# Pairwise bilinear interactions: another order of the first ten pairs, and of the products of pairs four to eight

## What was changed

The walk now begins (0,1), (0,2), (0,3), (0,4), (1,2), (1,3), (2,3), (1,4), (2,4), (3,4), and from (1,4) on it is as before. The load of pair four's weights is issued ahead of field 1's, and VectorE splits them before it touches row 1. Rows 1 and 2 are split beside the products of pairs one and three, in the main loop; ScalarE waits for the bias behind its high part of row 1. Field 4's first use moves from pair seven to pair four, and so does its place in the sorted list of loads: it is now issued ahead of the weights of pairs nine and ten. For pairs four to eight, TensorE first does the four products of high parts, then the four with the low weights, then the four with the low row, each kind behind a wait of its own; before, it waited for all parts and did the three kinds in turn for each half.

```diff
--- before.py
+++ after.py
@@ -23,8 +23,9 @@
 PAIRS = [(i, j) for i in range(FIELDS) for j in range(i + 1, FIELDS)]
 HEAD_ROWS = 4
 BLOCK_ROWS = 7
-WALK = [(i, j) for i in range(HEAD_ROWS) for j in range(i + 1, HEAD_ROWS)]
-WALK += [(i, j) for j in range(HEAD_ROWS, FIELDS) for i in range(min(j, BLOCK_ROWS))]
+PSUM_SLOTS = 4
+WALK = [(0, j) for j in range(1, 1 + PSUM_SLOTS)]
+WALK += [(i, j) for j in range(2, FIELDS) for i in range(min(j, BLOCK_ROWS)) if (i, j) not in WALK]
 WALK += [(i, j) for i in range(BLOCK_ROWS, FIELDS) for j in range(i + 1, FIELDS)]
 N = len(WALK)
 OUT_INDEX = [PAIRS.index(pair) for pair in WALK]
@@ -35,7 +36,6 @@
 RAW_SLOTS = 8
 WEIGHT_SLOTS = 6
 SPLIT_SLOTS = 8
-PSUM_SLOTS = 4
 PRODUCT_SLOTS = 3
 RESULT_SLOTS = 6
 assert N % DUO == RAW_SLOTS % DUO == WEIGHT_SLOTS % DUO == 0
@@ -59,11 +59,12 @@
 SPLIT_BESIDE = [first - SPLIT_LEAD for first in FIRST_AS_ROW[:LATE_ROWS]]
 SPLIT_BESIDE += [FIRST_AS_ROW[BLOCK_ROWS] + LATE_SPLIT_EVERY * (row - LATE_ROWS)
                  for row in range(LATE_ROWS, FIELDS - 1)]
+HEAD_PAIRS = range(PSUM_SLOTS - 1, HEAD)
 VECTOR_PIECES = sum(first < SPLIT_LEAD for first, _, _ in W_PIECES)
 
 
 
-FIRST_LOADS = [(False, 1), (False, 2), (True, 1), (False, 3), (False, 4), (True, 2), (False, 5)]
+FIRST_LOADS = [(False, 1), (False, 2), (False, 3), (True, 1), (False, 4), (True, 2), (False, 5)]
 SECOND_LOADS = [(True, 3), (False, 6), (False, 7)]
 W_LOADS = [(first - 1, False, m) for m, (first, _, _) in enumerate(W_PIECES) if first >= HEAD]
 X_LOADS = [(min(FIRST_USE[j] + 1, FIRST_AS_ROW[j] - 1 if j < FIELDS - 1 else N), True, j)
@@ -252,9 +253,6 @@
             for m in w_splits(None):
                 make_w_hi(m)
                 make_w_lo(m)
-                if m == VECTOR_PIECES - 2:
-                    for row in x_splits(None):
-                        make_x_lo(row)
 
             for u, (n, halves, rows) in enumerate(UNITS):
                 _, j = WALK[n]
@@ -271,10 +269,14 @@
                 for row in x_splits(n):
                     if row >= HEAD_ROWS:
                         make_x_hi(row)
+                if n < HEAD:
+                    for row in x_splits(n):
+                        make_x_lo(row)
                 for m in w_splits(n):
                     make_w_hi(m)
-                for row in x_splits(n):
-                    make_x_lo(row)
+                if n >= HEAD:
+                    for row in x_splits(n):
+                        make_x_lo(row)
 
             for c, (n, halves, rows) in enumerate(CHUNKS):
                 u = len(UNITS) + c
@@ -336,16 +338,35 @@
 
             for u, (n, halves, rows) in enumerate(ALL_UNITS[1:], 1):
                 row = WALK[n][0]
-                if row > 0 and n == FIRST_AS_ROW[row] and halves.start == 0:
-                    pe.wait_ge(x_split, row)
-                if halves.start == 0 and W_PIECES_DONE[n] != W_PIECES_DONE[n - 1]:
-                    wait_w_split(pe, n)
+                new_row = row > 0 and n == FIRST_AS_ROW[row] and halves.start == 0
                 if u >= PSUM_SLOTS:
                     pe.wait_ge(multiplied, u - PSUM_SLOTS + 1)
-                for half in range(halves.start, halves.stop):
-                    for k in range(HALVES):
-                        done = products(u, half, k, [(w_lo, x_hi), (w_hi, x_lo), (w_hi, x_hi)],
-                                        k == 0, k == HALVES - 1)
+                if n in HEAD_PAIRS:
+
+                    pe.wait_ge(w_hi_made, W_PIECES_DONE[n])
+                    if new_row:
+                        pe.wait_ge(head_x_hi_made, row)
+                    for half in range(HALVES):
+                        for k in range(HALVES):
+                            products(u, half, k, [(w_hi, x_hi)], k == 0, False)
+                    wait_w_split(pe, n)
+                    for half in range(HALVES):
+                        for k in range(HALVES):
+                            products(u, half, k, [(w_lo, x_hi)], False, False)
+                    if new_row:
+                        pe.wait_ge(x_split, row)
+                    for half in range(HALVES):
+                        for k in range(HALVES):
+                            done = products(u, half, k, [(w_hi, x_lo)], False, k == HALVES - 1)
+                else:
+                    if new_row:
+                        pe.wait_ge(x_split, row)
+                    if halves.start == 0 and W_PIECES_DONE[n] != W_PIECES_DONE[n - 1]:
+                        wait_w_split(pe, n)
+                    for half in range(halves.start, halves.stop):
+                        for k in range(HALVES):
+                            done = products(u, half, k, [(w_lo, x_hi), (w_hi, x_lo), (w_hi, x_hi)],
+                                            k == 0, k == HALVES - 1)
                 done.then_inc(summed, 1)
 
         @block.scalar
@@ -367,14 +388,12 @@
                 act.wait_ge(first_field_loaded[k], 16)
                 nc.scalar.activation(x_hi[:, 0, k], x_raw[:, 0, k], ACT_IDENTITY).then_inc(first_x_hi_made, 1)
 
-            for row in x_splits(None):
-                make_x_hi(row)
-
-            act.wait_ge(bias_loaded, 16)
             for u, (n, halves, rows) in enumerate(UNITS):
                 for row in x_splits(n):
                     if row < HEAD_ROWS:
                         make_x_hi(row)
+                if u == 0:
+                    act.wait_ge(bias_loaded, 16)
                 act.wait_ge(multiplied, u + 1)
                 if u >= RESULT_SLOTS:
                     act.wait_ge(stored[u % RESULT_SLOTS], 16 * (u // RESULT_SLOTS))
```

## The program it belongs to

```python
row_idx, col_idx = np.triu_indices(16, k=1)
p = emb_inputs[:, row_idx]          # 4096 x 120 x 256
q = emb_inputs[:, col_idx]
out = jnp.einsum('bpe,pef->bpf', p, weight) * q + bias
```

## Baseline

| | before |
|---|---|
| time, median of 3 runs | 341.9 us (340.44 to 342.72) |
| profiled execution, its own time | 342.18 us |
| its span on the slowest core | 340.6 us (cores 338.1 to 340.6) |
| granted TensorE clock of the cores | 0.997 to 1.0 |
| TensorE (PE) busy | 332.4 us, 98% of the span |
| VectorE (DVE) busy | 212.5 us, 62% |
| ScalarE (ACT) busy | 165.7 us, 49% |
| GpSimd (POOL) busy | 148.4 us, 44% |
| memory traffic | 302 GB/s over the span |

### One profiled run, no edit

One profiled execution on the slowest core, in us unless ns is written; L12 is line 12 of the kernel. 1 busy time (PEld: TensorE's weight loads), 2 busy tenths in 40 slices (PEclk: granted clock), 3 DMA queues, 4 the chain that ended last, 5 costly groups with the idle time before them and its releaser, 6 DMA issues.

```text
span 340.6 us, 4767 instructions; the slowest of 8 cores (338.1 to 340.6 us)
## 1 busy us (share of the span) xinstructions
PE 332.4 (98%) x1465; PEld 273.1 (80%) x1465; DVE 212.5 (62%) x222; ACT 165.7 (49%) x249; POOL 148.4 (44%) x64
## 2 busy tenths in 40 slices
PE   8799999999999999999999999999999999999995
PEld 5578888888888888888888888888888888888884
DVE  3499767667555556555555656557676877667554
ACT  3156654444545544445555444455454444555443
POOL 0035563643525344353535445354536544464420
PEclk9999999999999999999999999999999999999999
DMA  6999999999999999999998999887987889877446
GB/s 187 290 335 275 310 348 318 349 293 358 304 352 308 351 326 331 340 326 354 322 350 263 380 305 341 305 302 250 327 276 279 279 286 309 300 260 299 198 185 247
DMA packets 29689, 103.20 MB, mean 303 GB/s; under 512 B 3296, under 2 KB 3936, under 8 KB 29664
## 3 DMA queue, kind: packets, MB, share of 16 engines
q1 hardware_dynamic: 29232, 102.50, 90.8%
q10 hardware_dynamic: 432, 0.39, 0.4%
HBM read 39.97 MB, written 62.91 MB: 302 GB/s over the span
## 4 chain that ended last, share of the span: by engine, by line
PE 93%; DMA 3%; DVE 1%; issue 1%; SPq 0%; ACT 0%; DVEq 0%; ACTq 0%
PE xw L313 93%; DMA x_raw<-x 3%; ACT x_hi L356 0%; DVE chunk_product L284 0%; SPq L163 0%; SPq L189 0%; DVE w_lo L227 0%; DVE product L266 0%; DVE w_hi L221 0%; DVE result L290 0%; DVE x_lo L245 0%; DVEq L289 0%; DVEq L286 0%; DVEq L288 0%; DVEq L265 0%
## 5 line engine op out<-in xcount | busy, mean ns | idle before, releaser
L382 ACT ACTIVATE result<-product,bias_sb 128x512 f32<-128x512 f32 x239 | 159.9, 717 | 160.3 <-DVE product L266 160.1
L299 POOL TENSOR_TENSOR w_lo<-w_raw,w_hi 128x1024 fp32r<-128x1024 f32 (+1 forms) x60 | 148.2, 2471 | 178.7 <-DVE w_hi L221 178.7
L266 DVE TENSOR_TENSOR product<-xw,x_raw 128x1024 f32<-128x1024 f32 (+1 forms) x121 | 146.4, 1210 | 113.4 <-ACT result L382 91.8
L313 PE MATMUL xw<-x_hi,w_lo 128*128 128x512 f32 (+1 forms) x482 | 187.2, 389 | 2.6 <-DVE w_lo L227 2.6
L313 PE MATMUL xw<-x_hi,w_hi 128*128 128x512 f32 (+1 forms) x482 | 187.3, 389 | 0.6 <-ACT x_hi L368 0.6
L313 PE MATMUL xw<-x_lo,w_hi 128*128 128x512 f32 (+1 forms) x482 | 186.9, 388 | 0.0
L313 PEld LDWEIGHTS xw<-x_hi,w_lo 128*128 128x128 f32 x482 | 90.6, 188 | 23.0 <-issue 4.4
L313 PEld LDWEIGHTS xw<-x_hi,w_hi 128*128 128x128 f32 x482 | 90.5, 188 | 19.5 <-issue 1.2
L313 PEld LDWEIGHTS xw<-x_lo,w_hi 128*128 128x128 f32 x482 | 90.4, 188 | 18.7 <-issue 0.2
L221 DVE CAST w_hi<-w_raw 128x1024 fp32r<-128x1024 f32 (+2 forms) x65 | 42.6, 656 | 5.6 <-DMA w_raw<-w_first 5.6
L245 DVE TENSOR_TENSOR x_lo<-x_raw,x_hi 128x1024 fp32r<-128x1024 f32 x14 | 18.6, 1327 | 5.5 <-ACT x_hi L356 5.4
(11 more groups left out here) (4 smaller groups left out, 0.5 us busy)
## 6 DMA issues: line engine op xcount, KB each, us to landing
out<-result SPq DMA_DIRECT2D x118, 512.0 KB, 6.8
w_raw<-weight SPq DMA_DIRECT2D x56, 512.0 KB, 8.5
x_raw<-x SPq DMA_DIRECT2D x15, 512.0 KB, 10.9
w_raw<-w_head SPq DMA_DIRECT2D x7, 256.0 KB, 11.2
out<-result SPq DMA_DIRECT2D x3, 256.0 KB, 3.0
x_raw<-x_first SPq DMA_DIRECT2D x2, 256.0 KB, 4.1
w_raw<-w_first ACTq DMA_DIRECT2D x2, 128.0 KB, 4.3
out<-result SPq DMA_DIRECT2D x1, 128.0 KB, 2.5
```

What stands on the lines that cost most here:

```text
L266: nc.vector.tensor_tensor(product[:, u % PRODUCT_SLOTS, halves, rows], xw[:, u % PSUM_SLOTS, halves, rows], x_raw[:, j, halves, rows], ALU ...
L299: nc.gpsimd.tensor_tensor(w_lo[:, split, k], w_raw[:, raw, k], w_hi[:, split, k].bitcast(F32), ALU.subtract).then_inc(w_split, 1)
L313: done = nc.tensor.matmul(xw[:, u % PSUM_SLOTS, half, rows], w[:, n % WEIGHT_SLOTS, k, f], xs[:, row, k, rows], start=start and t == 0, st ...
L382: added = nc.scalar.activation(result[:, u % RESULT_SLOTS, half, rows], product[:, u % PRODUCT_SLOTS, half, rows], ACT_IDENTITY, bias=bias ...
```

## Expected

TensorE was taken to bound the kernel nearly everywhere. A gain of 2.1 us less 0.8 us given back makes 1.3 us, from 341.9 us to 340.6 us, range 338.8 to 342.2 us.

## Timing with the edit

New time over old: 0.9963, so close to no change.

| | before | after |
|---|---|---|
| time, median | 341.8 us | 340.3 us |
| ratio, 95% interval | | 0.9963 [0.9954, 0.9972] |
| profiled execution, its own time | 342.18 us | 340.36 us |
| its span, slowest core | 340.6 us | 338.8 us |
| spans of its eight cores | 338.1 to 340.6 us | 337.7 to 338.8 us |

The change made the kernel faster by 0.37% (0.28 to 0.46%), about 1.3 us; the ratio goes by the averages (341.6 and 340.3 us), while the two medians lie 1.5 us apart.

A forecast was written before the change was run, and what follows sets the result against it.

The forecast's parts named there:

- what bounds, and where the gain lies: Whole kernel: TensorE bounds it nearly everywhere, 314.75 us of products in one stretch; only its waits near the start can be won.
- The short wait ahead of pair two: Near the start: TensorE's first, short wait for weight splits, about 0.4 us, was to stay.
- the whole 2.13 us goes: Ahead of pair four: TensorE's 2.13 us wait vanishes if the weights of (0,4) are ready by 15.43 us.
- 0.8 us given back: Pairs five to nine: new TensorE waits of 0.8 us together, set against the gain.
- GpSimd's low weights for pair five (1,2): Ahead of pair five: GpSimd needs 1.29 us after VectorE's work; four high products, about 0.9 us, cover most of that.
- due at about 18.15 us: Pair five (1,2): the time at which it was expected to be due.
- the arrival of field 1: Loads near the start: field 1, issued behind another 256 KB, should land nearly 1 us later than 13.72 us.

## Review

### Why the prediction was right, and which of its terms were not

**The cause.** The kernel became 1.3 us faster (ratio 0.9963 [0.9954, 0.9972]) because the fourth pair, (0,4) instead of (1,2), no longer needs field 1 and its split. Before, TensorE had a gap ahead of pair four of 0 to 2.29 us, larger the later field 1 landed on that core: 0 where its high part started at 10.8 us, 0.6 us at 12.7 us, 2.29 us at 13.8 us (and 0.87 us at 13.7 us on a core that came to pair four late for another reason). After, none of the eight cores has a gap from pair two to the end of the full pairs. The new walk with the old order of loads, high products first, kept the whole gain (0.9962 [0.9944, 0.9979]); the new walk with its order of loads and the usual order of products kept it too, as far as the interval tells (0.9971 [0.9945, 0.9997]); the order of loads alone was worth nothing (1.0000 [0.9982, 1.0018]).

**Right: what bounds, and where the gain lies.** The prediction said that TensorE's products set the end everywhere but near the start, and that only the waits there could be won. 1422 products, from pair two into the last pair, take 322.6 us on the cores of after and took the same on the two cores of before that had met field 1 early. The short wait ahead of pair two, forecast to stay at about 0.4 us, stayed at 0.2 to 0.4 us on seven cores.

**Right in kind, too large in size: "the whole 2.13 us goes".** The prediction took the wait ahead of pair four, 2.13 us, as the gain. The wait went, but it was the wait of the one core where field 1 came last in one execution. The time is that of the slowest of eight cores, and which core that is, and how late, changes from run to run. Over 33 runs of before the cores' mean span was 338.9 us and the slowest core's 340.2 us on average; over 18 runs of after, taken at another time, 338.4 us and 338.8 us (beside those 33 runs, the new walk with the old order of loads had 338.5 and 339.0 us over 11 runs). So the average core won about 0.5 us and the slowest about 1.45 us: what the change took away is mostly the spread between the cores. The times show it as well: 340.21 to 340.64 us after, against 340.44 to 342.72 us before. Not all of that spread need be field 1's arrival: in 7 of the 33 runs of before the slowest core had a mean granted clock of 0.992 to 0.995, while no core of after was below 0.996. Without the runs that have such a core the slowest core of before averages 339.9 us, 1.1 us above that of after. Whether the change removed those too is not shown.

**Wrong: "0.8 us given back".** The prediction put new waits ahead of pairs five to nine at 0.8 us: field 1, issued behind another 256 KB, was to land nearly 1 us later than the 13.72 us of the slowest core, and GpSimd's low weights for pair five (1,2), which wait for row 1's low part and a cast, were to come late for TensorE. Nothing was given back: no core of after has a gap ahead of those pairs. Pair five was due at about 18.15 us and began at 17.6 to 18.4 us on seven cores, 19.05 us on the eighth. But field 1's high part started at 11.45 to 12.44 us, so pair five's low weights were done at 15.8 to 16.7 us, 1.3 us or more before the pair began. The step that failed is the arrival of field 1: the latest core of one execution had been taken for all, with 1 us added. Over three kernels with the old order of loads its high part started at 10.1 to 13.8 us, 11.8 us on average over 24 cores; over three with the new order at 11.3 to 13.9 us, 12.1 us on average. The 256 KB made the earliest cores about 1 us later, but not the latest ones, which set the waits.

The forecast of 340.6 us came so near to 340.3 us partly by luck, because these two errors go opposite ways: 2.13 us for a gain that is about 1.4 us for the slowest core of a usual run, and 0.8 us for a loss that is nil.

**What the order of the products is worth.** It is a second cover for the same wait, not a further gain that could be measured. In the profiled execution of after there was nothing for it to cover at pair five, whose low weights were there 1.3 us or more before that pair. Alone, on the old walk, it gave 0.9978 [0.9955, 1.0002], and a gap of only 0.16 us ahead of pair four with field 1's high part at 12.57 us, where a like core of before had 0.57 us at 12.34 us. With field 1 made late on purpose (13 to 15.5 us), the old walk with high products first lost 0.33% to the kernel before (1.0033 [1.0007, 1.0060]) and waited 0.4 to 1.8 us ahead of pair four on seven cores; with field 1 later still, the new walk with the usual products stayed level with it (0.9993 [0.9965, 1.0020]), with no gap ahead of pair four and waits of 0.3 to 1.4 us ahead of pair five only where field 1's high part started after 14 us. So the walk moves the latest harmless start of field 1's high part from about 11.5 us to about 13.7 us; the order of products by itself moves it to about 12.5 us (read from the gaps of eight cores in each case, so rough). What it adds on top of the walk was too small to measure. In two of twelve runs of the new walk with the usual products one core was 2.7 and 3.6 us behind the next slowest, at a mean granted clock of 0.994 and 0.992; none of 18 runs of after had such a core, and why is open.

**Left open.** Why field 1 lands at different times on the eight cores, 10.8 to 13.8 us in one execution with the same loads in the same order, was not tried. The moved load of field 4 was not tried by itself; no wait after shows it. The new walk and the moved splits of rows and weights were always changed together, so the runs do not part them.

### What to carry to other kernels

When the time is that of the slowest of several cores, a wait for a load is worth what it costs the core with the latest arrival, so read it on every core and not on the one that the profile happens to show. Work that needs only what is already on the chip belongs in front of the first work that needs the next load: one pair of 2.73 us took the lateness of a load off the path. Two covers for the same wait did not measurably add up here; test each alone, and test them with the load made late on purpose to see which one holds.

### What the runs showed of the hardware that was not expected

On the slowest core after, core 2, TensorE's first products ran at about half their later pace. Timeline of TensorE on that core; each row of two begins 0.85 us after the one before, so 0.43 us a product, and at the end the step is 0.23 us:

```profile
...
5.96 1.19 PE L315 MATMUL xw<-x_hi,w_hi 128*128 128x512 f32 x2 [0.65 <-ACT x_hi L389]
...
6.95 1.05 PE L315 MATMUL xw<-x_hi,w_lo 128*128 128x512 f32 x2
...
7.80 1.05 PE L315 MATMUL xw<-x_lo,w_hi 128*128 128x512 f32 x2
...
10.36 0.65 PE L315 MATMUL xw<-x_lo,w_hi 128*128 128x512 f32 x2
...
10.85 0.40 PE L315 MATMUL xw<-x_hi,w_lo 128*128 128x512 f32 x1
11.09 0.40 PE L315 MATMUL xw<-x_lo,w_hi 128*128 128x512 f32 x1
...
```

The warm-up products had ended at 5.31 us and the engine had been idle for 0.65 us; core 0 of the same execution had been idle for 0.91 us and ran at 0.23 us a product from the start. So the idle time does not tell the two apart, but the warm-up does: its 19 products took 4.21 us on core 2 and 3.52 us on core 0, so core 0 had reached the faster pace before its first real product. In all eight kept profiles, every core whose warm-up took less than 4.21 us ran its first products at the faster pace. The granted clock reads 1.00 in this stretch, so that column does not show the slower pace; the steps do, and their ratio, 1.9, is near that of the two levels, 1.2 and 2.4 GHz. The Trainium skill, "TensorE: Matmul & The Clock Gate", section "Wait — 56ns, not 53.3ns?", gives 426.7 ns from start to start for 512 columns while the array is cold and 215.7 ns once warm. The 0.43 us here agrees with the first; the later step of this kernel, 322.62 us / 1422 = 227 ns, is 11 ns longer than the second, and no run shows why. Pair two began at 10.85 us on this core and at 9.35 to 10.17 us on the others, which is why this core, without a single wait behind its first product, was the slowest at 338.8 us.

The pace can also fall again later. With field 1 late on the old walk, high products first, one core waited 1.71 us ahead of pair two:

```profile
...
11.29 0.61 PE L314 MATMUL xw<-x_hi,w_lo 128*128 128x512 f32 x1 [1.71 <-DVE w_lo L228]
...
```

From there its granted clock read 0.54 until 14.6 us, mostly the lower level, and its products came 0.41 to 0.43 us apart; the core's mean granted clock over the whole span was 0.993. That the wait caused the fall is not shown: core 5 of before waited 2.13 us ahead of pair four, and its products behind the wait came 0.23 us apart.
